# Two homes for a batch's averages, and GpSimd's division and ScalarE's elu passes placed later

**Profiler page.** One profiled execution on the slowest core, in us unless ns is written; L12 is line 12 of the kernel. 1 busy time (PEld: TensorE's weight loads), 2 busy tenths in 40 slices (PEclk: granted clock), 3 DMA queues, 4 the chain that ended last, 5 costly groups with the idle time before them and its releaser, 6 DMA issues.

```text
span 168.5 us, 3361 instructions
## 1 busy us (share of the span) xinstructions
PE 154.3 (92%) x1329; PEld 152.0 (90%) x1329; DVE 142.3 (84%) x264; ACT 108.1 (64%) x161; POOL 63.1 (37%) x50
## 2 busy tenths in 40 slices
PE   5688996999999999999999999999999999999920
PEld 5677996999999999999999999999999999899920
DVE  1756499799998999899989999899989538999980
ACT  3066999955965698486875597459748877050560
POOL 2431330405345164608062524525453116143441
PEclk9999999999999999999999999999999999999995
DMA  5999999999972999099925996299503000300321
GB/s 156 372 427 424 426 416 417 417 418 421 417 319 99 356 428 375 12 309 422 428 89 187 383 424 259 109 350 420 247 0 124 4 0 2 124 4 0 140 82 41
DMA packets 8371, 42.33 MB, mean 251 GB/s; under 512 B 928, under 2 KB 2080, under 8 KB 4384
## 3 DMA queue, kind: packets, MB, share of 16 engines
q1 hardware_dynamic: 8352, 42.08, 62.5%
HBM read 37.88 MB, written 4.19 MB: 250 GB/s over the span
## 4 chain that ended last, share of the span: by engine, by line
PE 71%; DVE 16%; ACT 4%; DMA 2%; issue 2%; SPq 0%; POOLq 0%; POOL 0%
PE acc L646 53%; DVE weights L464 7%; PE prep L623 7%; PE g_row L641 4%; PE prep L612 4%; DMA w_all<-in_params 2%; DVE y L543 2%; PE acc L681 2%; ACT hT L288 1%; DVE xn L438 1%; DVE num L539 1%; ACT edges L327 1%; PE prep L627 1%; DVE hT L549 1%; DVE stats L422 1%
## 5 line engine op out<-in xcount | busy, mean ns | idle before, releaser
L646 PE MATMUL acc<-v,weights 128*128 128x129 f32 x1024 | 119.7, 275 | 0.9 <-DVE weights L464 0.5
L646 PEld LDWEIGHTS acc<-v,weights 128*128 128x128 f32 x1024 | 117.0, 192 | 1.7 <-DVE weights L464 0.7
L464 DVE SCALAR_TENSOR_TENSOR weights<-g_row,q_col,edges 128x1024 f32<-128x1024 f32 x64 | 79.4, 1275 | 7.3 <-PE g_row L641 5.0
L327 ACT ACTIVATE edges<-adj_cols 128x2048 bf16<-128x2048 int32 x31 | 58.8, 1906 | 25.5 <-DVE weights L464 25.5
L236 POOL TENSOR_TENSOR v<-wh,b_col 128x1032 f32<-128x1032 f32 (+2 forms) x9 | 15.4, 1720 | 36.9 <-ACT b_col L321 36.9
L231 POOL TENSOR_TENSOR rstd<-var,neg_half 128x8 f32<-128x8 f32 (+1 forms) x9 | 13.5, 1503 | 40.0 <-DVE var L427 40.0
L438 DVE TENSOR_SCALAR xn<-xs,stats,rstd 128x128 f32<-128x128 f32 x64 | 22.8, 418 | 2.1 <-POOL rstd L231 2.1
L248 POOL TENSOR_TENSOR res<-ey,xs 128x1024 f32<-128x1024 f32 x7 | 16.5, 2356 | 12.8 <-DVE ey L483 12.8
L623 PE MATMUL prep<-w_all,hT 128*128 128x130 f32 x128 | 15.9, 276 | 0.5 <-ACT hT L288 0.5
L623 PEld LDWEIGHTS prep<-w_all,hT 128*128 128x128 f32 x128 | 15.0, 191 | 1.1 <-ACT hT L288 0.7
L242 POOL TENSOR_TENSOR y<-num,rden 128x1024 f32<-128x1024 f32 x7 | 13.3, 1897 | 7.0 <-DVE rden L479 7.0
(11 more groups left out here) (46 smaller groups left out, 67.8 us busy)
## 6 DMA issues: line engine op xcount, KB each, us to landing
adj_cols<-in_adj_turned SPq DMA_DIRECT2D x31, 1024.0 KB, 12.6
xs<-in_x SPq DMA_DIRECT2D x7, 512.0 KB, 5.7
out<-res SPq DMA_DIRECT2D x7, 512.0 KB, 3.0
adj_cols<-in_adj_turned SPq DMA_DIRECT2D x2, 512.0 KB, 6.0
xs<-in_x SPq DMA_DIRECT2D x2, 256.0 KB, 2.9
out<-xn SPq DMA_DIRECT2D x8, 64.0 KB, 1.6
w_all<-in_params SPq DMA_DIRECT2D x1, 129.0 KB, 4.1
```

Source lines behind the costliest of these rows:

```text
L327: nc.scalar.activation(edges[:, 2 * c:2 * c + 2], adj_cols[:, slot], ACT.Relu, scale=LARGE).then_inc(edges_ready, 1)
L464: nc.vector.scalar_tensor_tensor(weights[:, jt], g_row[:, :], q_col[:, n % 2, jt:jt + 1], edges[:, jt], ALU.max, ALU.min).then_inc(weighte ...
L646: return nc.tensor.matmul(bank_of(i), weights[:, jt, i * P:(i + 1) * P], v[:, n % 2, jt], start=jt == 0 and i % 3 == 0, stop=jt == TILES - ...
```

**Starting point.**

| what | before |
|---|---|
| median of three runs | 169.86 us (169.39 to 170.51) |
| the profiled execution's own time, its span | 170.28 us, 168.5 us |
| TensorE busy | 154.3 us (92%) |
| VectorE busy | 142.3 us (84%) |
| ScalarE busy | 108.1 us (64%) |
| GpSimd busy | 63.1 us (37%) |
| mean granted TensorE clock | 0.988 |
| `fill_m` of three batches begins at | 46.53, 64.69, 82.85 us |
| all waits of TensorE by the list of waits | 6.8 us in 7 waits; the longest for edge weights and for a bank's copy 0.5 and 0.4 us |
| GpSimd's division in one batch | 96.05 to 97.95 us |

**Computes.**

```python
h = jnp.maximum(_layernorm(x, axis=-1), 0.0)           # x: (8, 1024, 128)
Wh = jnp.einsum('bni,oi->bno', h, W)
si, sj = Wh @ a1, Wh @ a2
e = leaky_relu(si[:, :, None] + sj[:, None, :], 0.2)
attention = softmax(jnp.where(adj > 0, e, -9e15))      # adj: (8, 1024, 1024)
h_prime = jnp.einsum('bij,bjo->bio', attention, Wh)
out = x + elu(h_prime)
```

**Patch.**

`num` and `rden` are doubled and chosen by the batch's parity. `divide` waits until the normalisations of the batch three further on are done. In ScalarE's order the two elu passes go behind the shifted exponential and one pass of edge marking. In VectorE's order all eight normalisations stand together, and `score_maxima` comes ahead of the sixth strip of edge weights.

```diff
-        num = sb("num", [P, TILES, NW])
-        rden = sb("rden", [P, TILES])
+        num = sb("num", [P, 2, TILES, NW])
+        rden = sb("rden", [P, 2, TILES])
...
             def divide(n):
                 pool.wait_ge(rden_ready, n + 1)
-                nc.gpsimd.tensor_tensor(tiles(y[:, :]), num[:, :, 0:D], spread(rden[:, :], TILES),
+                if n + 3 < BATCHES:
+                    pool.wait_ge(xn_ready, 2 * (n + 4))
+                nc.gpsimd.tensor_tensor(tiles(y[:, :]), num[:, n % 2, :, 0:D], spread(rden[:, n % 2], TILES),
                                         ALU.mult).then_inc(y_ready, 1)
...
                     exp_factors(n + 1)
+                if n < LAST:
+                    exp_shifted(n + 1)
+                    mark_edges(n + 1, 2)
                 if n > 0:
                     exp_of_negative_part(n - 1)
                 if n < LAST:
-                    exp_shifted(n + 1)
-                    mark_edges(n + 1, 2)
                     mark_edges(n + 1, 3)
...
                 if b == 0:
-                    wait(dve, y_ready, n)
+                    wait(dve, y_ready, n - 1)
...
                     normalise(n + 2, 0)
-                edge_weights(n, 5)
+                    normalise(n + 2, 1)
                 if n < LAST:
                     score_maxima(n + 1)
-                if n + 2 < BATCHES:
-                    normalise(n + 2, 1)
+                edge_weights(n, 5)
                 if n < LAST:
                     score_shift(n + 1)
```

More of the change, by code:

```diff
@@ L341, in _ @@
             act.wait_ge(consts_ready, CONSTANTS)
-            nc.scalar.activation(rden[:, :], neg_half[:, :], ACT.Exp).then_inc(warmed, 1)
+            nc.scalar.activation(rden[:, 0], neg_half[:, :], ACT.Exp).then_inc(warmed, 1)
             drain_hT(0, 0)
@@ L470, in copy_bank @@
                 if b == 0:
-                    wait(dve, y_ready, n)
+                    wait(dve, y_ready, n - 1)
                 src = acc[b][:, 0:(t1 - t0) * NW].rearrange("p (t c) -> p t c", c=NW)
-                nc.vector.tensor_tensor(num[:, t0:t1], src,
+                nc.vector.tensor_tensor(num[:, n % 2, t0:t1], src,
                                         tiny_row[:, n % 2:n % 2 + 1, :].to_broadcast([P, t1 - t0, NW]),
@@ L478, in denominators @@
                 dve.wait_ge(num_copied, len(BANKS) * (n + 1))
-                nc.vector.reciprocal(rden[:, :], num[:, :, D]).then_inc(rden_ready, 1)
+                nc.vector.reciprocal(rden[:, n % 2], num[:, n % 2, :, D]).then_inc(rden_ready, 1)
             def elu(n):
@@ L538, in average @@
                 dve.wait_ge(last_summed, k + 1)
-                nc.vector.tensor_tensor(num[:, i], bank_of(i), tiny_row[:, LAST % 2], ALU.add).then_inc(last_copied, 1)
+                nc.vector.tensor_tensor(num[:, LAST % 2, i], bank_of(i), tiny_row[:, LAST % 2], ALU.add).then_inc(last_copied, 1)
                 dve.wait_ge(last_copied, k + 1)
-                nc.vector.reciprocal(rden[:, i:i + 1], num[:, i, D:NW]).then_inc(last_rden, 1)
+                nc.vector.reciprocal(rden[:, LAST % 2, i:i + 1], num[:, LAST % 2, i, D:NW]).then_inc(last_rden, 1)
                 dve.wait_ge(last_rden, k + 1)
-                nc.vector.tensor_scalar(y[:, i * D:(i + 1) * D], num[:, i, 0:D], rden[:, i:i + 1], None,
+                nc.vector.tensor_scalar(y[:, i * D:(i + 1) * D], num[:, LAST % 2, i, 0:D], rden[:, LAST % 2, i:i + 1], None,
                                         ALU.mult).then_inc(last_y, 1)
```

**Effect.** Run time went up by 3.4%.

The kernel takes 175.66 us after the change (median of four runs, 175.60 to 176.47) against 169.76 us before in the same comparison (169.39 to 170.51): a ratio of 1.034, with a 95% interval of 1.031 to 1.038. It is slower by 5.9 us. The profiled executions have spans of 173.9 and 168.5 us, at mean granted TensorE clocks of 0.989 and 0.988.

The account below looks back on a forecast made before the run. TensorE was taken to bound the middle of the run at about 18.2 us per batch. 169.9 + 6.7 us (6.3 over six batches, 0.4 before the last), less a little, gave 176.3 us, range 172.8 to 178.5.

Parts of the forecast that it names:

- TensorE set the pace with hardly a gap: Middle of the run: TensorE needs about 18.2 us per batch, VectorE nearly as full, so VectorE delay beyond slack stalls TensorE.
- the elu would begin some 1.9 us later: VectorE's elu, begun at 85.76 us, would wait for ScalarE's two elu passes, ending near 87.7 us, and end at 88.9.
- the next batch's first strip of edge weights 1.3 us later: VectorE's strip behind the elu, begun at 87.61 us after an idle 0.64, would begin 1.3 us later.
- 1.0 to 1.1 us would be lost in each batch: TensorE's stall at late bank copies in each of six batches, 6.3 us in all.
- a delay of 1.3 us: How much later VectorE would begin the next batch's first strip, then run without a pause to the bank copies.
- a slack of 0.3: Bank copy ended near 92.2 us, TensorE's products reach that bank near 92.5: about 0.3 us to spare.
- the loss would come again in every batch: Every stall moves the next maximum as well, so the stall counts in each of six batches: 6.3 us.
- the shorter normalisations would gain nothing: VectorE's first four normalisations save about 1.05 us per batch, ahead of a wait for TensorE's maximum; counted as nothing.
- the extra for the last batch: Added 0.4 us before the last batch, which has no transposes ahead of its products.
- about 0.3 us off: The forecast's "less a little", taken from 169.9 + 6.7 to reach 176.3 us.
- the earlier maxima: With shorter normalisations, they would let TensorE and VectorE run ahead; part of the opposite case, near 169 us.
- The strongest way to the other side: TensorE and VectorE run ahead, elu's delay stays within slack, near 169 us; chances: faster by over 1% 0.05, within 1% 0.07.

**Why the prediction was right in its cause and a little high in its sum.**

The change makes the kernel slower because ScalarE now does a 1.9 us pass of edge marking before the two elu passes. VectorE, which runs in program order, waits 1.8 us at its elu in each of six batches, and the bank copies that stand behind the elu come too late for TensorE. A batch takes 19.19 us instead of 18.16. Moving ScalarE's passes alone, in the kernel before, gave the same 19.2 us per batch and 176.6 us.

- That TensorE set the pace with hardly a gap, so that a late VectorE would cost at once, held: before the change the chain of waits that sets the end ran through TensorE alone in the middle of the run.
- That the elu would begin some 1.9 us later (87.7 us instead of 85.76 in one batch), and the next batch's first strip of edge weights 1.3 us later, held. Measured from the reduction of the maximum, the elu began 2.6 us later before the change and 4.5 us later after it; the next strip began 4.45 us later before and 5.64 after, a delay of 1.2.
- That 1.0 to 1.1 us would be lost in each batch, at the second bank, held: 1.03 us per batch, with TensorE's stop seen just there. Its two terms, a delay of 1.3 us less a slack of 0.3, were both too large, and that their errors cancelled is luck. The copies of the second and third bank began 8.58 us behind the reduction of the maximum before the change and 9.69 us after it, a delay of 1.1 us. As 1.03 us were lost, slack took up about 0.1.
- That the loss would come again in every batch, because each stall delays the next maximum, held. The loop of 19.19 us closes through the maximum. With the elu moved behind the copies, and ScalarE as late as ever, the batch fell back to 18.20 us.
- That the shorter normalisations would gain nothing held in the changed kernel: the time saved was spent before the maximum, where VectorE's wait rose from 0.15 to 1.10 us.
- The term of the sum that was most mis-sized is the extra for the last batch. It was set at 0.4 us above an ordinary stall, and measured 0.1: 1.1 us in all against 1.03. The prediction also took about 0.3 us off without naming a source, and the earlier maxima gave no lasting gain: TensorE's wait for the second maximum shrank from 1.43 to 1.27 us, and the batch that followed it was 0.16 us longer (18.44 against 18.28). These two errors cancelled as well, again by luck. As measured, the terms come to 169.9 + 6 x 1.03 + 0.1 = 176.2 us, against the 176.3 predicted and the 175.66 measured; the rest is within the spread of the runs, 1.1 us for the kernel before.
- The strongest way to the other side, that the elu's delay would stay within the slack of the two engines, did not happen: VectorE's slack of 0.64 us ahead of the next batch's first strips of edge weights was used up and the copies still came late.

What the prediction left out is why the two moves belong together. With ScalarE's order put back and the division left late, the kernel took 171.9 us, 1.8 more than before: the passes then wait for the division, the shifted exponential behind them is late, and GpSimd's scaling of the rows falls on VectorE's elu, which takes 2.45 us instead of 1.22. Placing the passes later avoids that collision, and pays 1.03 us per batch for it. No order tried here is faster than the kernel before; others were not tried.

**What to carry to other kernels.**

When a pass on a side engine is moved later, look for the engine that waits for it and read what stands behind that wait in its program order; here a result that nobody needed soon stood ahead of the copies that TensorE needed at once. Work saved on an engine just ahead of a wait turns into idle time, and an operation moved away from one collision has to be followed to the next. A small stall on the engine that sets the pace is paid in every pass of the loop when its end releases the thing that caused it.

**What the runs showed of the hardware that was not expected.**

- VectorE's elu, with two float32 inputs in SBUF, doubled from 1.22 to 2.45 us beside a GpSimd operation of 1.91 us, as four normalisations had from 1.10 to 2.15 beside its division before the change. Even a VectorE operation on 128x8 elements, of 0.17 us, took 1.01 us when it fell beside GpSimd's addition of the input, in the kernel with the elu moved behind the copies: in four batches it ended 0.03 or 0.04 us behind that addition (at 77.29 and 77.26 us in one). The strips of edge weights, whose inputs are one tensor in PSUM and one bfloat16 tensor in SBUF, do not show this: in the changed kernel two of them took 2.46 us from 65.55 us on, beside GpSimd's scaling from 66.05 to 67.96 us, and one took 1.28 us in the kernel before (from 98.72 us) with GpSimd idle.
- In the kernel with the passes behind both markings TensorE stood still for 2.1 us in each of five batches and then, six matmuls later, for 0.7 us in most. In four of these its granted clock then fell to the lower of its two levels, 1.2 GHz instead of 2.4: it was 0.50 from 82 to 85 us and 1.00 again from 86 us. In the first it fell behind the stop of 2.1 us alone (0.50 from 58 us), and in one batch it stayed at 1.00 after both stops. With stops of 0.7 us in each batch, as in the changed kernel, it stayed at 1.00. A lost microsecond can so cost more than itself: up to 23.1 us for such a batch against 21.4.
